# The output gate by ScalarE's SiLU instead of a tanh and a VectorE product, in a recurrent language-model layer

**Trace summary.** How to read it: one execution, slowest core, us unless ns; L and a number is a source line. 1 busy time by engine, 2 the same in 40 slices (tenths; PEclk the granted TensorE clock), 3 DMA queues, 4 the chain that set the end, 5 groups by cost and what they waited for, 6 DMA issues and landing times.

```text
span 1765.9 us, 29859 instructions
## 1 busy us (share of the span) xinstructions
PE 1672.4 (95%) x10368; PEld 1240.4 (70%) x10368; DVE 1500.1 (85%) x2357; ACT 1075.1 (61%) x2121; POOL 1393.3 (79%) x978
## 2 busy tenths in 40 slices
PE   2789999999999999999999999999999999999974
PEld 1567777777777777777777777777777777777742
DVE  1598988988898899888899888989988898998881
ACT  3346666666665666666667666666766666676443
POOL 2488888888888888888888888888888888888740
PEclk9799999999999999999999999999999999999987
DMA  6154455544445544444554444555444455544420
GB/s 218 36 110 92 103 122 121 110 90 87 96 104 122 121 109 92 86 95 105 121 121 105 89 85 96 111 121 121 105 90 87 94 111 121 121 104 88 82 64 24
DMA packets 166835, 180.27 MB, mean 102 GB/s; under 512 B 18912, under 2 KB 151584, under 8 KB 166560
## 3 DMA queue, kind: packets, MB, share of 16 engines
q1 hardware_dynamic: 152864, 142.72, 39.9%
q0 software_dynamic: 5120, 18.88, 3.6%
q10 hardware_dynamic: 8704, 16.78, 2.6%
HBM read 27.31 MB, written 16.78 MB: 25 GB/s over the span
## 4 chain that ended last, share of the span: by engine, by line
PE 86%; DMA 3%; POOL 3%; DVE 3%; ACT 2%; issue 2%; SPq 0%; POOLq 0%; DVEq 0%; ACTq 0%
PE W L859 35%; PE W L1027 13%; PE W L1040 7%; PE O L1011 7%; PE W L939 5%; PE R L859 4%; PE W L866 4%; PE W L909 3%; DMA h<-in_tok,idx_u 2%; PE W L991 2%; PE W L1049 1%; POOL kv L425 1%; PE W L999 1%; PE W L887 1%; PE W L876 1%
## 5 line engine op out<-in xcount | busy, mean ns | idle before, releaser
L425 POOL TENSOR_TENSOR kv<-vB,kT 128x512 f32<-128x512 f32 x512 | 642.5, 1279 | 77.5 <-DVE state L806 72.1
L806 DVE TENSOR_TENSOR_SCAN state<-DK,state,kv 128x256 f32<-128x256 f32 x1024 | 692.9, 730 | 5.0 <-POOL kv L425 2.5
L415 POOL TENSOR_TENSOR mx<-mx,xT 128x1024 f32<-128x1024 f32 x160 | 348.6, 2179 | 42.5 <-DVE mx L780 42.5
L816 DVE TENSOR_TENSOR state<-state,R 128x1024 f32<-128x1024 f32 x256 | 306.1, 1206 | 0.0
L780 DVE TENSOR_TENSOR mx<-W,delta 128x512 f32<-128x512 f32 x320 | 211.1, 677 | 58.0 <-PE W L939 57.3
L1027 PE MATMUL W<-wo_s,yT 128*128 128x512 f32 x512 | 236.1, 605 | 12.9 <-POOL yT L447 12.6
L859 PE MATMUL W<-mx,wg_s 128*128 128x256 f32 x1024 | 234.9, 382 | 0.0
L859 PE MATMUL W<-mx,wv_s 128*128 128x256 f32 x1024 | 233.7, 381 | 0.0
L859 PEld LDWEIGHTS W<-mx,wg_s 128*128 128x128 f32 x1024 | 189.6, 190 | 36.4 <-issue 13.2
L859 PEld LDWEIGHTS W<-mx,wv_s 128*128 128x128 f32 x1024 | 189.5, 190 | 25.4
L1027 PEld LDWEIGHTS W<-wo_s,yT 128*128 128x128 f32 x512 | 97.1, 199 | 108.5 <-issue 93.2
(11 more groups left out here) (111 smaller groups left out, 2937.5 us busy)
## 6 DMA issues: line engine op xcount, KB each, us to landing
vB<-vT SPq DMA_DIRECT2D x1024, 128.0 KB
out_h<-h ACTq DMA_DIRECT2D x32, 512.0 KB, 5.1
state<-in_wx SPq DMA_DIRECT2D x1, 1280.0 KB, 8.7
wv_s<-in_wv SPq DMA_DIRECT2D x1, 1024.0 KB, 13.4
state<-in_w_ffn_t SPq DMA_DIRECT2D x1, 1024.0 KB, 15.1
state<-in_w_ffn SPq DMA_DIRECT2D x1, 1024.0 KB, 18.0
h<-in_tok,idx_u POOLq DMA_INDIRECT x64, 4.8
wg_s<-in_wg SPq DMA_DIRECT2D x1, 1024.0 KB, 8.5
```

The costliest lines, as they stand in the source:

```text
L415: nc.gpsimd.tensor_tensor(m, m, xT[:, n.off % 2, :, 1:TB + 1], ALU.add).then_inc(p_add, 1)
L425: nc.gpsimd.tensor_tensor(kv[:, v % KVRING, :, :], vB[:, u % VRING, :, :], kT[:, j.off % 2, :, :], ALU.mult)\
L806: ins = nc.vector.tensor_tensor_scan(state[:, v, hh, 1:TB + 1], d_t[:, hh, :], kv[:, v % KVRING, hh, :], state[:, v, hh, 0:1], ALU.mult, A ...
L816: nc.vector.tensor_tensor(s, s, R[:, :].rearrange("p (m a t) -> p m a t", m=1, a=HH).to_broadcast([P, 2, HH, TB]), ALU.mult)\
```

**Old kernel.**

| | before |
|---|---|
| time, median of 3 runs | 1765.39 us (1765.36 to 1767.48) |
| the profiled execution's own time | 1767.63 us |
| its span | 1765.9 us |
| TensorE matmul (PE) busy | 1672.4 us, 95% |
| TensorE weight load (PEld) busy | 1240.4 us, 70% |
| VectorE (DVE) busy | 1500.1 us, 85% |
| GpSimd (POOL) busy | 1393.3 us, 79% |
| ScalarE (ACT) busy | 1075.1 us, 61% |
| chain that ended last, shares | PE 86%, DMA 3%, POOL 3%, DVE 3%, ACT 2%, issue 2% |
| granted TensorE clock, mean of the span | 0.98 |

**Reference program.**

```python
def _forward(x, mu_x, Wx1, Wx2, Wr, Ww1, Ww2, bw, Wk, Wv, Wg, bonus, gn_w, gn_b, Wo):
    delta = jnp.pad(x[:, :-1], ((0, 0), (1, 0), (0, 0))) - x
    z = jnp.tanh((x + delta * mu_x) @ Wx1).reshape(Bn, Ln, 5, RLO)
    mus = jnp.einsum('blnr,nrd->blnd', z, Wx2)
    mr, mw, mk, mv, mg = (mus[:, :, i] for i in range(5))
    r = (x + delta * mr) @ Wr
    w = jnp.tanh((x + delta * mw) @ Ww1) @ Ww2 + bw
    k = (x + delta * mk) @ Wk
    v = (x + delta * mv) @ Wv
    g = (x + delta * mg) @ Wg
    ...
    decay = jnp.exp(-jnp.exp(heads(w, HQK)))
    def step(S, inp):
        rt, kt, vt, dt = inp
        kv = kt[..., :, None] * vt[..., None, :]
        ot = jnp.einsum('bhk,bhkv->bhv', rt, S + bonus[None, :, :, None] * kv)
        return (S * dt[..., :, None] + kv, ot)
    ...
    on = (o - mean) * jax.lax.rsqrt(var + EPS) * gn_w + gn_b
    gh = g.reshape(Bn, Ln, NH, HV)
    o = on * (gh * jax.nn.sigmoid(gh))
    return o.reshape(Bn, Ln, DV) @ Wo

h = tok(x)                                   # W[x] + A[x] @ B
h = h + _forward(layernorm(h), ...)
h = h + layernorm(h) @ binarise(weight).T + bias
```

**Modification.**

`gate` is written by one ScalarE activation, SiLU, from each of the two banks, and this instruction also empties the bank. The tanh, the VectorE product, the halved weights and their semaphores go; the scaling of the output takes the norm's weights unhalved. GpSimd's product now waits for the two banks' emptying. The list SCHEDULE is also another one: the piece `dv_gate` is gone, and the order of pieces on every engine has moved in places. On ScalarE, `act_th` 0, which stood ahead of the first `act_f`, now stands between `act_store` and `act_rg`, and `act_n1` stands behind `act_t2`; on TensorE, `pe_red` 0 now stands behind `pe_zr` 0 and `pe_agT` ahead of `pe_zr` 1; on VectorE both `dv_out` follow each other.

```diff
-    ("dv_mus", 5, -18), ("pe_proj", 1, -9), ("act_zr", 0, -22), ("gp_kv", 13, -25), ("dv_scan", 8, -19),
...
-    ("gp_sq", 0, -25), ("pe_red", 2, -10), ("dv_prod", 7, -19), ("dv_gate", 0, -18), ("act_v", 0, -22), ("pe_red", 3, -10),
...
-    ("act_mx0", 0, -21), ("dv_scan", 3, -18), ("gp_kv", 7, -24), ("dv_scan", 4, -18), ("pe_pg", 1, -9), ("act_c", 1, -22),
-    ("gp_gate", 0, -25), ("dv_ruk", 0, -18), ("sp_spread", 11, -12), ("pe_zr", 0, -8), ("dv_on", 0, -19),
-    ("act_th", 0, -22), ("gp_kv", 8, -24), ("dv_prod", 0, -18), ("pe_zr", 1, -8), ("act_f", 0, -24), ("dv_zl", 0, -17),
...
+    ("dv_on", 0, -22), ("pe_fT", 1, -11), ("act_t2", 0, -25), ("gp_delta", 0, -25), ("dv_ruk", 0, -21),
+    ("sp_spread", 6, -13), ("pe_proj", 4, -9), ("act_n1", 0, -24), ("dv_zl", 0, -20), ("gp_add", 4, -26),
...
+    ("act_store", 0, -27), ("dv_scan", 12, -21), ("sp_spread", 15, -13), ("pe_xT", 0, -7), ("act_th", 0, -25),
+    ("gp_kv", 8, -26), ("dv_scan", 13, -21), ("pe_xT", 1, -7), ("dv_prod", 4, -21), ("act_rg", 0, -26), ("gp_kv", 9, -26),
...
@@ def gated(t, _):
                 wait(pool, a_y, t.times(1, 1))
+                for i in range(2):
+                    emptied(pool, t, f"pg{i}")
                 nc.gpsimd.tensor_tensor(yT[:, :, :], yT[:, :, :], gate[:, t.off % 2, :, :], ALU.mult).then_inc(p_y, 1)
@@ block.scalar
-            nc.scalar.mul(gn_half[:, :], vec_s[:, NC_GW:NC_GW + 2 * VT], 0.5).then_inc(c_gn, 1)
-            act.wait_ge(c_gn, 1)
...
-            def gate_tanh(n, i):
+            def gate_silu(n, i):
                 if i == 0:
 
                     wait(act, p_y, n.times(1, -1))
-                w = filled(act, n, f"pg{i}")
-                nc.scalar.activation(gate[:, n.off % 2, 2 * i:2 * i + 2, :], w[:, :].rearrange("p (m t) -> p m t", m=2),
-                                     ACT.Tanh, scale=0.5).then_inc(a_th, 1)
+                take(n, f"pg{i}", gate[:, n.off % 2, 2 * i:2 * i + 2, :], lambda w: w[:, :].rearrange("p (m t) -> p m t", m=2), ACT.Silu)
...
                     ins = nc.scalar.activation(yT[:, m, :], ob[:, t.off % 2, m, :], ACT.Identity,
-                                               bias=gn_half[:, VT + m:VT + m + 1], scale=gn_half[:, m:m + 1])
+                                               bias=vec_s[:, NC_GB + m:NC_GB + m + 1], scale=vec_s[:, NC_GW + m:NC_GW + m + 1])
@@ block.vector
-            def gate_mult(n, i):
-
-                dve.wait_ge(a_th, n.times(2, i + 1))
-                gt = gate[:, n.off % 2, 2 * i:2 * i + 2, :]
-                nc.vector.scalar_tensor_tensor(gt, gt, 1.0, W[BANK[f"pg{i}"]][:, :].rearrange("p (m t) -> p m t", m=2), ALU.add, ALU.mult)\
-                    .then_inc(free[BANK[f"pg{i}"]], 1)
```

More of the change, by code:

```diff
@@ L55 @@
-    ("gp_kv", 2, -24), ("act_xT", 1, -21), ("pe_w2", 0, -9), ("dv_scan", 14, -19), ("gp_kv", 3, -24), ("dv_scan", 15, -19),
-    ("act_s2", 0, -24), ("pe_ffn", 1, -11), ("sp_spread", 7, -12), ("dv_prod", 6, -19), ("act_n2", 0, -24),
-    ("gp_sq", 0, -25), ("pe_red", 2, -10), ("dv_prod", 7, -19), ("dv_gate", 0, -18), ("act_v", 0, -22), ("pe_red", 3, -10),
-    ("gp_kv", 4, -24), ("sp_spread", 8, -12), ("dv_ob", 0, -19), ("act_v", 1, -22), ("pe_fT", 0, -11), ("dv_scan", 0, -18),
-    ("gp_kv", 5, -24), ("dv_ob", 1, -19), ("pe_fT", 1, -11), ("act_c", 0, -22), ("dv_out", 0, -20), ("sp_spread", 9, -12),
@@ L60 @@
-    ("gp_gather", 0, -22), ("pe_proj", 4, -9), ("act_yT", 0, -24), ("dv_out", 1, -20), ("dv_scan", 1, -18),
-    ("pe_var", 0, -10), ("gp_kv", 6, -24), ("act_yT", 1, -24), ("dv_scan", 2, -18), ("sp_spread", 10, -12), ("pe_z", 0, -8),
-    ("act_mx0", 0, -21), ("dv_scan", 3, -18), ("gp_kv", 7, -24), ("dv_scan", 4, -18), ("pe_pg", 1, -9), ("act_c", 1, -22),
-    ("gp_gate", 0, -25), ("dv_ruk", 0, -18), ("sp_spread", 11, -12), ("pe_zr", 0, -8), ("dv_on", 0, -19),
-    ("act_th", 0, -22), ("gp_kv", 8, -24), ("dv_prod", 0, -18), ("pe_zr", 1, -8), ("act_f", 0, -24), ("dv_zl", 0, -17),
@@ new lines @@
+    ("sp_spread", 6, -13), ("pe_proj", 4, -9), ("act_n1", 0, -24), ("dv_zl", 0, -20), ("gp_add", 4, -26),
+    ("dv_scan", 4, -21), ("pe_var", 0, -10), ("act_k", 0, -25), ("gp_mix0", 0, -25), ("dv_scan", 5, -21),
+    ("sp_spread", 7, -13), ("pe_z", 0, -8), ("act_xT", 0, -24), ("dv_scan", 6, -21), ("gp_kv", 0, -26), ("pe_pg", 1, -9),
+    ("dv_agl", 0, -19), ("act_s2", 0, -27), ("dv_mus", 0, -20), ("sp_spread", 8, -13), ("pe_zr", 0, -8), ("gp_kv", 1, -26),
+    ("act_xT", 1, -24), ("dv_mus", 1, -20), ("pe_red", 0, -9), ("dv_lora", 0, -19), ("act_n2", 0, -27), ("gp_kv", 2, -26),
@@ new lines @@
+    ("dv_scan", 7, -21), ("sp_spread", 9, -13), ("pe_agT", 0, -7), ("act_v", 0, -25), ("dv_lora", 1, -19),
+    ("gp_sq", 0, -27), ("pe_zr", 1, -8), ("dv_prod", 2, -21), ("act_v", 1, -25), ("gp_kv", 3, -26), ("pe_bs", 0, -9),
+    ("dv_h2", 0, -22), ("sp_spread", 10, -13), ("act_yT", 0, -27), ("dv_mus", 2, -20), ("pe_mus", 0, -8),
+    ("gp_gather", 0, -24), ("dv_mus", 3, -20), ("act_mx0", 0, -24), ("pe_lora", 0, -7), ("dv_scan", 8, -21),
+    ("sp_spread", 11, -13), ("gp_kv", 4, -26), ("act_yT", 1, -27), ("dv_scan", 9, -21), ("pe_wo", 0, -10),
@@ new lines @@
+    ("dv_prod", 3, -21), ("gp_kv", 5, -26), ("act_ew", 0, -25), ("pe_mus", 1, -8), ("dv_h2", 1, -22),
+    ("sp_spread", 12, -13), ("act_c", 1, -25), ("gp_kv", 6, -26), ("pe_proj", 0, -8), ("dv_mus", 4, -20),
+    ("dv_mus", 5, -20), ("act_f", 0, -27), ("pe_wo", 1, -10), ("gp_gate", 0, -27), ("dv_scan", 10, -21),
+    ("sp_spread", 13, -13), ("act_d", 0, -25), ("pe_mus", 2, -8), ("dv_mus", 6, -20), ("gp_kv", 7, -26), ("dv_mus", 7, -20),
+    ("pe_proj", 1, -8), ("act_f", 1, -27), ("dv_mus", 8, -20), ("sp_spread", 14, -13), ("gp_bonus", 0, -26),
@@ new lines @@
+    ("pe_mus", 3, -8), ("act_sq", 0, -26), ("dv_mus", 9, -20), ("dv_scan", 11, -21), ("pe_red", 1, -9), ("gp_add", 0, -25),
+    ("act_store", 0, -27), ("dv_scan", 12, -21), ("sp_spread", 15, -13), ("pe_xT", 0, -7), ("act_th", 0, -25),
+    ("gp_kv", 8, -26), ("dv_scan", 13, -21), ("pe_xT", 1, -7), ("dv_prod", 4, -21), ("act_rg", 0, -26), ("gp_kv", 9, -26),
+    ("dv_prod", 5, -21), ("sp_spread", 0, -12), ("pe_mus", 4, -8), ("act_c", 2, -25), ("dv_prod", 6, -21),
+    ("gp_add", 1, -25), ("pe_pv", 0, -8), ("dv_yl", 0, -22), ("act_z", 0, -24), ("dv_yl", 1, -22), ("sp_spread", 1, -12),
@@ new lines @@
+    ("pe_pv", 1, -8), ("gp_kv", 10, -26), ("act_y", 0, -26), ("dv_scan", 14, -21), ("pe_w2", 0, -8), ("gp_kv", 11, -26),
+    ("dv_scan", 15, -21), ("act_th", 1, -25), ("pe_yT", 0, -10), ("dv_ob", 0, -21), ("sp_spread", 2, -12),
+    ("gp_add", 2, -25), ("act_zr", 0, -24), ("dv_prod", 7, -21), ("pe_yT", 1, -10), ("dv_scan", 0, -20), ("act_c", 3, -25),
+    ("gp_kv", 12, -26), ("pe_pg", 0, -8), ("dv_ob", 1, -21), ("sp_spread", 3, -12), ("act_agT", 0, -23), ("dv_out", 0, -22),
+    ("pe_ffn", 0, -10), ("gp_add", 3, -25), ("dv_out", 1, -22), ("act_c", 0, -24), ("pe_ffn", 1, -10), ("dv_scan", 1, -20),
@@ L74 @@
+    ("sp_spread", 4, -12), ("gp_kv", 13, -26), ("act_zr", 1, -24), ("pe_red", 2, -9), ("dv_scan", 2, -20),
+    ("gp_kv", 14, -26), ("dv_prod", 0, -20), ("act_bs", 0, -25), ("pe_red", 3, -9), ("dv_scan", 3, -20),
+    ("sp_spread", 5, -12), ("gp_kv", 15, -26), ("act_s1", 0, -23), ("pe_fT", 0, -10), ("dv_prod", 1, -20),
 ]
@@ L187, in tower_kernel @@
         eps_s = sb("eps_s", [P, 1])
-        gn_half = sb("gn_half", [P, 2 * VT])
         alpha = sb("alpha", [P, KD])
@@ L252, in tower_kernel @@
         w_f = sem("ffn_weights_loaded")
-        c_gn = sem("norm_weights_halved")
         c_k = sem("constants_ready")
@@ L278, in tower_kernel @@
         p_add = sem("mixed")
-        a_th = sem("gate_tanh_done")
         a_d = sem("decay_set")
@@ L671, in _ @@
                        "act_mx0": mix0_scale, "act_c": carry, "act_z": z_tanh, "act_zr": z_rows, "act_t2": decay_tanh, "act_ew": decay_exp,
-                       "act_d": decay, "act_k": k_out, "act_v": v_out, "act_th": gate_tanh, "act_bs": bonus_sums, "act_sq": squares,
+                       "act_d": decay, "act_k": k_out, "act_v": v_out, "act_th": gate_silu, "act_bs": bonus_sums, "act_sq": squares,
                        "act_rg": rstd_o, "act_y": scaled, "act_f": ffn_out, "act_yT": y_turned, "act_store": store})
@@ L844, in _ @@
             whole_run({"dv_lora": add_lora, "dv_agl": split_lora_rows, "dv_zl": split_z, "dv_mus": mix_times_delta,
-                       "dv_gate": gate_mult, "dv_scan": scan, "dv_prod": products, "dv_ruk": bonus_product, "dv_ob": sum_o,
+                       "dv_scan": scan, "dv_prod": products, "dv_ruk": bonus_product, "dv_ob": sum_o,
                        "dv_on": normalise, "dv_h2": add_attention, "dv_yl": split_y, "dv_out": add_ffn})
```

**Outcome.** Run time went up by 0.78%.

| | before | after |
|---|---|---|
| time, median (lowest to highest) | 1766.43 us (1765.36 to 1768.53) | 1779.16 us (1776.75 to 1782.6) |
| ratio to before, 95% interval | | 1.0078 (1.0061 to 1.0094) |
| span of the profiled execution | 1765.9 us | 1780.8 us |
| VectorE busy | 1500.1 us | 1472.6 us |
| ScalarE busy | 1075.1 us | 1152.3 us |

What follows compares the result with a forecast made beforehand. The prediction took TensorE to bound the steady part; its work 0, waits for gathered rows -1 us, and start and tail about -1 us summed to about -2 us, giving 1763.4 us, range 1755 to 1777.

Steps and rivals of the forecast that it cites:

- TensorE sets the pace: Steady part: 23 periods of 51.37 us make 1181.5 of 1186.1 us, so only 4.6 us are waits.
- taking out VectorE's products is worth little: Each block loses two VectorE products of 682 ns, 43.7 us in all; the steady part does not wait for VectorE.
- Three loads more a block: ScalarE: if SiLU has its own table, two loads for it and one for Tanh, 3.85 us a block, 123 us.
- The load ahead of Ln is absorbed: ScalarE between store and Ln: load and SiLU, 1.88 us, just absorbed by waits of 2.63 us a block.
- The prediction's way to the other side: Extra loads overrun the slack by 0.4 us a block, TensorE stalls 13 us, time 1778 us; slower given 0.28.
- The new order was priced at -1 us: Waits for gathered rows: store up to 0.7 us earlier, while the matmul needing them also moves up; -1 us.
- TensorE's part at 0: Term of the sum for TensorE: its work is unchanged, 0.
- The start and the tail were put at -1 us: At the start and the tail VectorE sheds 1.4 us a block on the chain, about -1 us.

**Why the prediction was wrong.**

**The main cause.** The time got worse by 0.78% because the new order of pieces, which the change brought along, has TensorE ask for the first mixed operand 3.75 us earlier in the block than before (in a typical block 14.29 in place of 18.04 us after the start of the z projection), while GpSimd delivers it only 0.26 us sooner; TensorE then waits 0.59 us a block for it (13.6 us over 23 blocks). Two kernels that share every instruction and differ only in the order show what the order is worth: with a plain tanh as the gate (the product left out, no further table loads) the old order took 0.9969 (0.9957 to 0.9982) of the time before, the new order 1.0056 (1.0039 to 1.0073), so 0.9%, or 15.4 us by 0.0087 x 1766 us. The new order's kernel without the loads shows the same wait for the same operand (12.5 us) as the changed kernel, and its blocks take as long: 1612.2 and 1612.3 us from the first to the last projection of r, against 1599.0 us before. That the order costs the time is shown by these runs; that it does so through this one wait is read from the traces, and the two runs that took it away by moving a single piece each put another wait in its place.

**The second cause, which the new order hides.** SiLU's table loads are a cost of their own, but not on top. In the old order they took the time from 0.9969 to 1.0053, so 0.84%; in the new order from 1.0056 to 1.0078, a step whose intervals (1.0039 to 1.0073, 1.0061 to 1.0094) overlap. The traces show why. The load ahead of the second gate half puts the copies of the z rows 1.0 us later in either order (7.14 in place of 6.15 us after the start of the z projection). In the old order TensorE takes these copies 7.7 us after that start (867.45 - 859.76), and with the load it has to wait for them; in the new order a small piece (`pe_red` 0, 1.07 us of matmuls) stands ahead of them, so that it takes them at 8.6 us (921.99 - 913.38) with or without the load, and does not wait. So the new order loosens the place where the loads cost time and tightens another, by more. SiLU would not have paid in the old order either: 1.0053 (1.0036 to 1.0071).

What share falls to which depends on the path. The product dropped, then the order, then the loads: -0.3%, +0.9%, +0.2%. The product dropped, then the loads, then the order: -0.3%, +0.8%, +0.3%. The last step of each is within the noise. What holds the changed kernel itself is the order's wait: its trace has no wait of TensorE for those copies.

**That TensorE sets the pace: right.** Its matmuls were busy 1672.4 us before and 1670.6 us after, and all of the loss is TensorE waiting, not working.

**That taking out VectorE's products is worth little: right.** 43.7 us of products out of the way were worth 0.31% (5.5 us) in the old order with nothing put in their place.

**Three loads more a block: two came.** The prediction counted a load for each half of the gate and one for the tanh behind them, 123 us; the profile has 63 loads, 80.8 us. In the timeline the decay's tanh (`t`) ran behind the second SiLU (`gate`) without a load; the next load came for Ln, at 930.85 us:

```profile
920.02 0.60 ACT L470 ACTIVATE gate<-W 128x512 f32<-128x512 f32 x1
...
930.45 0.38 ACT L470 ACTIVATE t<-W 64x256 f32<-64x256 f32 x1 [2.10 <-PE W L847]
930.85 1.28 ACT L495 ACT_TABLE_LOAD   x1
```

So Tanh runs from SiLU's table as well as from Exp's. The Trainium skill ("ScalarE activation tables: per-element evaluation and per-set limits", section "What a function is on this engine") says that functions of different sets are one load of 1283 ns apart and functions of one set need none; every load here took 1283 ns.

**The load ahead of Ln is absorbed: right.** The prediction set the load and SiLU of the first gate half, 1.88 us, against 2.63 us a block in which ScalarE waited for TensorE before Ln and before the tanh of z. These waits fell from 60.4 us (23.9 and 36.5) to 12.5 us over 23 blocks, so 2.08 us a block were used up, and ScalarE still waits for TensorE there: the tanh of z did not become late.

**The second load was not looked at: a gap, but not what decided.** The sum set nothing against the load of the second gate half, which stands right ahead of the copies that TensorE's next matmuls need. In the old order with SiLU it overruns: the load ran from 972.31 to 973.59 us, and TensorE's weight load stood 0.26 us for the copy behind it; that kernel lost 0.30 us a block. The prediction's way to the other side (loads that overrun by 0.4 us a block, 1778 us) was right in mechanism for that kernel and not far off in size. In the changed kernel the loads do not bind, so it is chance that its 1778 us lies next to the measured 1779.16.

**The new order was priced at -1 us: the step that failed and decided the sign.** The sum put TensorE's part at 0 and checked one consequence of the new order, the waits for gathered rows. Those did fall, from 8.4 to 6.1 us at the weight loads and from 2.7 to 0.5 us at the matmuls. It did not go through the other operands that TensorE takes earlier, and the wait for the first mix, 13.6 us, was the term it lacked. The trace before had the answer: the first mix ended at 875.00 us and its projection started at 877.80 us, 2.8 us of slack, while the piece that the new list lets it overtake, the second half of the output projection with the small matmuls behind it, takes 4.0 us (873.80 to 877.80 us).

**The start and the tail were put at -1 us: together they became 1.6 us longer.** The start is 0.8 us shorter and the tail, behind the last projection of r, 2.4 us longer (88.0 against 85.6 us). The longer tail goes with the order: without the loads it is 88.2 us in the new order and 86.1 us in the old.

**Left open.** Which piece of the new order would have to go back was not settled. Two were tried alone, and each moved the wait to another place: with the output projection first again the wait for the mix went, and TensorE waited 14.1 us for VectorE to empty a bank (ratio 1.0093); with the gather two products later GpSimd's wait for the store went, and TensorE waited for the rows (1.0252). What the new order costs with the old tanh and product is not settled either, as that run (1.013) waited for a product whose place was chosen for it.

**What to carry to other kernels.**

Where one engine is full and the others are fitted around it, a change of order has to be checked operand by operand: for each piece that the full engine takes earlier, compare the slack that its operand had in the trace with the length of the pieces overtaken. A cheaper instruction that needs another table is to be charged with its load at each place where it stands, by what waits behind that place, not by the engine's busy share. What two changes cost need not add: here the new order gave the place behind the load 0.9 us more and took more than its slack from another. Take each away with the other absent before either is called small.

**What the runs showed of the hardware.**

Ln followed by Exp loaded a table each time, 1283 ns apiece, 64 and 64 times for the layer norms in every kernel here, though the Trainium skill ("ScalarE: Activation LUTs", section "Table sets: the hidden batching unit") tells of one set that has both and one load for the pair; here the measurement decides; why that set was not in use no run shows. Tanh ran without a load both behind Exp (none for the 64 tanh of the gate before) and behind SiLU (none ahead of the decay's tanh in the timeline; 63 loads for 64 SiLU in the whole run).
